# Last pair of a mixed decoder: keys and queries ahead of the router, two score and two transpose banks, scatters tied to steps

### What is the reference?

```python
# fifth block (h = 8 heads of 64)
q = (x @ Wq).reshape(B, Sq, h, d).transpose(0, 2, 1, 3)
k = (context @ Wk).reshape(B, -1, h, d).transpose(0, 2, 1, 3)
v = (context @ Wv).reshape(B, -1, h, d).transpose(0, 2, 1, 3)
scores = jnp.einsum('bhid,bhjd->bhij', q, k) * scale
attn = jax.nn.softmax(scores, axis=-1)
out = jnp.einsum('bhij,bhjd->bhid', attn, v)
return out.transpose(0, 2, 1, 3).reshape(B, Sq, h * d) @ Wo + bo
# sixth block
logits = xf @ Wr + br
topv, topi = jax.lax.top_k(logits, K)
gates = jax.nn.softmax(topv, axis=-1)
sel = jax.nn.one_hot(topi, E, dtype=jnp.int32).sum(1)
rank = jnp.cumsum(sel, axis=0) - sel
keep = (sel > 0) & (rank < cap)
# the kept rows of each expert are gathered; then per expert
h = jax.nn.gelu(jnp.einsum('ecd,edh->ech', xg, W1) + b1[:, None, :], approximate=False)
out = jnp.einsum('ech,ehd->ecd', h, W2) + b2[:, None, :]
# and added to their tokens, weighted by the gates
...
x = x + _L1_xattn_ref(_layernorm(x, axis=-1), ctx_768, ...)
x = x + _L1_ffn_ref(_layernorm(x, axis=-1), ...)
```

### What does the change do?

Three things change in the call with n absent and q present. In `mixer(3, 2, None)` TensorE does the keys, the transposes of the normalised rows and the queries before the router's transposes and the router, and ScalarE copies in the same order. In the last call (`at.lone`) the scores and the transposes take turns in two banks each, the scores of a unit are made one unit ahead, the four value blocks are made in a row right behind the first scores, and the projection has a bank of its own and runs two steps later; the rank matmuls follow the values, and VectorE does the comparison and the choice of experts before the first maximum and the ranks and places before the second. GpSimd waits before each tile's two scatters for one more finished unit. Other calls keep their order.

```diff
--- before.py
+++ after.py
@@ -48,7 +48,7 @@
 END_STEPS = 5
 HEAD_STEPS, TAIL_STEPS, CROSS_STEPS = 47, 5, 22
 ACT_STEPS = 2 * UNITS
-CROSS_SLOTS = 36
+CROSS_SLOTS = 38
 ROUTED_EARLY = 43
 VALUE_COPIES = (0, 1, 6, 8)
 
@@ -173,6 +173,14 @@
     if p is not None:
         return p + 1, p, 0 if q is None else q
     return (0, 0, 0) if q is None else (PAIRS, PAIRS, q)
+
+
+class CrossBanks:
+
+
+
+    def __init__(self, lone, score, tr, out):
+        self.lone, self.score, self.tr, self.rows, self.out = lone, score, tr, out[0], out[1]
 
 
 class Arena:
@@ -333,7 +341,15 @@
     bank_head, bank_score, bank_tr, bank_av = pt[0], pt[1], po[0], po[1]
     x_banks, z_banks = (pt[0], pa[0], pa[1], pa[2]), (pa[0], pa[2], pt[0], pt[1])
     proj_banks, xp_bank = (pa[3], pt[0]), pa[1]
+    def cross_banks(p, n):
+
+        if p is None and n is None:
+            return CrossBanks(True, lone_score, lone_tr, (lone_out, lone_out))
+        return CrossBanks(False, (bank_score, bank_score), (bank_tr, bank_tr), (bank_tr, bank_score))
+
+    lone_values = (po[1], pa[2], pa[3], po[0])
     value_banks, route_banks, route_bank = (po[1], po[1], po[0], po[0]), (pa[2], pa[3]), pa[2]
+    lone_score, lone_tr, lone_out = (pt[1], pt[0]), (po[0], pa[3]), pa[2]
     dt_banks, late_banks = (pa[3], pa[0], pa[1], pa[2]), (po[0], po[1], pt[0], pt[1])
 
 
@@ -585,6 +601,8 @@
             pool.wait_ge(places_ready, places)
             pool.wait_ge(xf_kept, end // TT + 1)
             for i in range(first, end):
+                if places == 1:
+                    pool.wait_ge(av2_done, 16 * (PAIRS - 1) + i + 1)
                 for k in range(2):
                     nc.gpsimd.indirect_dma_start(
                         out=rows_to, out_offset=bass.IndirectOffsetOnAxis(ap=into[k][:, i:i + 1], axis=0), in_=hst[:, i, :], in_offset=None,
@@ -812,6 +830,13 @@
                 step.passed(stepped)
                 a_(past_start(dA[i % len(dA)]), past_start(steps16[i % 2]), ACT.Copy, scale=-1.0 / DECAY_STEPS, bias=DECAY_TOP).then_inc(da_ready, 1)
 
+            at = cross_banks(p, n)
+            drain = 2 if at.lone else 0
+
+            def value_out(m, banks):
+                act.wait_ge(v2_done, TT * q + m + 1)
+                nc.scalar.copy(vv[:, m, :], banks[m][:, :]).then_inc(v2_out, 1)
+
             def cross(i):
 
                 if i % 2 == 0 and 1 <= i // 2 <= 16:
@@ -821,22 +846,23 @@
                     if u >= 2:
                         act.wait_ge(pT_done, 16 * q + u - 1)
                     for b in range(2):
-                        last = a_(pexp[u % 2][:, b, :], bank_score[:, b * S:(b + 1) * S], ACT.Exp, bias=nm[:, u % 4, b:b + 1], scale=SCALE,
+                        last = a_(pexp[u % 2][:, b, :], at.score[u % 2][:, b * S:(b + 1) * S], ACT.Exp, bias=nm[:, u % 4, b:b + 1], scale=SCALE,
                                   accum_out=sm[:, tile, h0 + 2 * b:h0 + 2 * b + 1])
                     last.then_inc(pexp_ready, 1)
-                if i in VALUE_COPIES:
-                    m = VALUE_COPIES.index(i)
-                    act.wait_ge(v2_done, TT * q + m + 1)
-                    nc.scalar.copy(vv[:, m, :], value_banks[m][:, :]).then_inc(v2_out, 1)
-                if i % 2 == 1 and 0 <= (i - 3) // 2 < 16:
-                    u = (i - 3) // 2
+                if i in (0, 2) and at.lone:
+                    for m in range(i, i + 2):
+                        value_out(m, lone_values)
+                if i in VALUE_COPIES and not at.lone:
+                    value_out(VALUE_COPIES.index(i), value_banks)
+                if i % 2 == 1 and 0 <= (i - 3 - drain) // 2 < 16:
+                    u = (i - 3 - drain) // 2
                     act.wait_ge(pT_done, 16 * q + u + 1)
                     if u >= 2:
                         act.wait_ge(av2_done, 16 * q + u - 1)
-                    nc.scalar.copy(pT[u % 2], bank_tr[:, :].rearrange("p (b i) -> p b i", b=4)).then_inc(pT_out, 1)
-                if i % 8 == 3 and i >= 11:
-                    act.wait_ge(at2T_done, 4 * q + (i - 11) // 8 + 1)
-                    nc.scalar.copy(at2T, bank_tr[:, :].rearrange("p (k t) -> p k t", k=QC)).then_inc(at2T_out, 1)
+                    nc.scalar.copy(pT[u % 2], at.tr[u % 2][:, :].rearrange("p (b i) -> p b i", b=4)).then_inc(pT_out, 1)
+                if i % 8 == 3 + drain and i >= 11:
+                    act.wait_ge(at2T_done, 4 * q + (i - 11 - drain) // 8 + 1)
+                    nc.scalar.copy(at2T, at.rows[:, :].rearrange("p (k t) -> p k t", k=QC)).then_inc(at2T_out, 1)
 
             if p is not None:
                 step.at(ACT_STEPS * p + 2)
@@ -897,14 +923,14 @@
                     a_(soft_e[:, half], soft_e[:, half], ACT.Exp, scale=-1.0).then_inc(soft_e_ready, 1)
                 z_half(2)
                 z_half(3)
-            if q is not None:
+            routed = LATE_X if q is not None and n is not None else 0
+            if routed:
                 for s in range(2):
                     late(s, xrT[:, :, s * S:(s + 1) * S], route_banks[s])
             if n is not None:
                 for k, half in enumerate(halves):
                     act.wait_ge(soft_u_ready, 2 * n + k + 1)
                     a_(soft_l[:, half], soft_d[:, half], ACT.Ln).then_inc(soft_ready, 1)
-            routed = LATE_X if q is not None else 0
             if p is not None:
                 for k in range(4):
                     late(routed + k, kT[:, k, :], late_banks[k])
@@ -916,6 +942,9 @@
             if p is not None:
                 for k in range(4):
                     late(routed + 6 + k, qT[:, k, :], late_banks[(6 + k) % 4])
+            if n is None:
+                for s in range(2):
+                    late((LATE if p is not None else 0) + s, xrT[:, :, s * S:(s + 1) * S], route_banks[s])
 
         ssm_and_cross(act, mixer)
         top_gates(NT - TT, NT, 2)
@@ -1188,14 +1217,12 @@
 
         def early_routing(i):
 
-            if i == 1:
+            if i == 0:
                 dve.wait_ge(logits_ready, PAIRS - 1)
                 compared(0, NT - TT)
-            if i == 3:
                 chosen(0, NT - TT)
-            if i == 5:
+            if i == 1:
                 ranked(0, NT - TT, 1)
-            if i == 7:
                 placed(0, NT - TT)
             if i == 9:
                 weighed(0, NT - TT, 1)
@@ -1319,7 +1348,7 @@
                 if i % 2 == 0 and i // 2 < 16:
                     u = i // 2
                     dve.wait_ge(s2_done, 16 * q + u + 1)
-                    step.after(v.tensor_reduce(mx[:, u % 4, :], bank_score[:, :].rearrange("p (b j) -> p b j", b=2), AX, ALU.max))
+                    step.after(v.tensor_reduce(mx[:, u % 4, :], at.score[u % 2][:, :].rearrange("p (b j) -> p b j", b=2), AX, ALU.max))
                     v.tensor_scalar(nm[:, u % 4, :], mx[:, u % 4, :], -SCALE, None, ALU.mult).then_inc(nm_ready, 1)
                 if i % 8 == 0 and i >= 8:
                     tile = i // 8 - 1
@@ -1327,13 +1356,13 @@
                     step.after(v.reciprocal(sm[:, tile, :], sm[:, tile, :]))
                     v.tensor_tensor(at2.rearrange("p (h d) -> p h d", h=QH), bank_av[:, :].rearrange("p (h d) -> p h d", h=QH),
                                     sm[:, tile, :].unsqueeze(2).broadcast_to([P, QH, QD]), ALU.mult).then_inc(at2_ready, 1)
-                if i % 8 == 3 and i >= 11:
-                    tile = (i - 11) // 8
+                if i % 8 == 3 + drain and i >= 11 + drain:
+                    tile = (i - 11 - drain) // 8
                     row_of = xst[:, bass.ds(q * TT + tile, 1), :].rearrange("p a d -> p (a d)")
                     dve.wait_ge(wo2_done, 4 * q + tile + 1)
                     if tile == 0:
                         dve.wait_ge(xc_ready, q + 1)
-                    v.tensor_tensor(row_of, bank_score[:, 0:D], row_of, ALU.add).then_inc(wo2_out, 1)
+                    v.tensor_tensor(row_of, at.out[:, 0:D], row_of, ALU.add).then_inc(wo2_out, 1)
 
             def drive(i):
 
@@ -1405,8 +1434,11 @@
                 elif n is not None:
                     head(i)
                 elif i:
+                    if i == 1:
+                        early_routing(0)
                     cross(i - 1)
-                    early_routing(i - 1)
+                    if i > 1:
+                        early_routing(i - 1)
             if q is not None:
                 cross(UNITS - 1)
             if p is not None:
@@ -1431,7 +1463,7 @@
                 hold(dve, xc_ready, p + 1)
                 statistics(rows)
             if q is not None:
-                cross(UNITS + 3)
+                cross(UNITS + 3 + drain)
                 dve.wait_ge(wo2_out, 4 * q + 4)
                 step.apart(v.tensor_tensor(xst[:, ts(q, TT), :], xst[:, ts(q, TT), :], wide(r_xo, TT), ALU.add))
             if p is not None:
@@ -1686,6 +1718,8 @@
             heads, tails, ends = begun(p, q)
             late_base = LATE * tails + LATE_X * ends
```

(84 more changed lines are left out.)

### What did one profiled run look like?

One profiled execution on the slowest core, in us unless ns is written; L12 is line 12 of the kernel. 1 busy time (PEld: TensorE's weight loads), 2 busy tenths in 40 slices (PEclk: granted clock), 3 DMA queues, 4 the chain that ended last, 5 costly groups with the idle time before them and its releaser, 6 DMA issues. The chain is left out here.

```text
span 2629.8 us, 31266 instructions
## 1 busy us (share of the span) xinstructions
PE 2168.8 (82%) x11024; PEld 1327.3 (50%) x11024; DVE 1634.4 (62%) x2717; ACT 1030.7 (39%) x1611; POOL 289.7 (11%) x332
## 2 busy tenths in 40 slices
PE   6999999999999988754668887977888778749994
PEld 4666666666666655431323344434444434536662
DVE  6555555555555566447999999999999952120002
ACT  1222222222222222115765867587668712212220
POOL 1111111111111111100000000010000002110005
PEclk8999999999999999867779987988899876559997
DMA  6000100010001000010110111111001120003333
GB/s 219 1 0 17 46 2 0 17 41 8 0 17 41 7 0 0 1 40 33 54 49 23 47 40 38 34 38 37 27 33 55 48 68 30 15 19 100 100 100 112
DMA packets 57469, 102.55 MB, mean 39 GB/s; under 512 B 7828, under 2 KB 39087, under 8 KB 56832
## 3 DMA queue, kind: packets, MB, share of 16 engines
q1 hardware_dynamic: 54272, 93.67, 10.8%
q0 software_dynamic: 3072, 7.28, 0.9%
HBM read 87.10 MB, written 14.94 MB: 39 GB/s over the span
## 5 line engine op out<-in xcount | busy, mean ns | idle before, releaser
L1788 PE MATMUL pa<-arena 128*128 128x512 f32 x512 | 306.4, 728 | 97.7 <-DVE arena L1363 97.5
L1355 DVE TENSOR_TENSOR_SCAN arena<-arena 128x1024 f32<-128x1024 f32 x128 | 292.3, 2284 | 8.4 <-ACT arena L813 8.0
L1576 PE MATMUL po<-arena 128*128 128x256 f32 x1024 | 230.1, 381 | 0.0
L1566 PE MATMUL pa<-arena 128*128 128x512 f32 x512 | 227.9, 598 | 0.8 <-ACT arena L661 0.8
L1788 PEld LDWEIGHTS pa<-arena 128*128 128x128 f32 x512 | 103.4, 221 | 228.8 <-DVE arena L1363 127.5
L676 ACT COPY arena<-po 128x512 f32<-128x512 f32 x64 | 37.5, 586 | 462.6 <-PE po L1531 462.6
L1576 PEld LDWEIGHTS po<-arena 128*128 128x128 f32 x1024 | 191.2, 189 | 31.9 <-issue 3.5
L528 POOL TENSOR_SCALAR arena<-arena 128x2 f32<-128x2 f32 (+1 forms) x92 | 27.5, 299 | 1602.4 <-DVE arena L1222 932.0
L797 ACT ACTIVATE arena<-arena 128x510 f32<-128x510 f32 x256 | 170.4, 716 | 59.1 <-DVE arena L1355 51.5
L1497 PE MATMUL po<-arena 128*128 128x128 f32 x492 | 94.0, 326 | 117.5 <-ACT arena L824 74.9
L1052 DVE TENSOR_TENSOR arena<-pa,arena 128x512 f32<-128x512 f32 x256 | 158.4, 681 | 25.9 <-PE pa L1511 25.0
(11 more groups left out here) (254 smaller groups left out, 3701.0 us busy)
## 6 DMA issues: line engine op xcount, KB each, us to landing
arena<-bc_rows SPq DMA_DIRECT2D x64, 512.0 KB, 4.4
arena<-in_L_ffn_W SPq DMA_DIRECT2D x16, 1024.0 KB, 7.3
arena<-in_L_attn_W SPq DMA_DIRECT2D x8, 1024.0 KB, 5.2
rows_to_experts<-arena SPq DMA_DIRECT2D x4, 1024.0 KB, 12.6
arena<-rows_to_experts SPq DMA_DIRECT2D x8, 512.0 KB, 8.5
rows_from_experts<-arena SPq DMA_DIRECT2D x8, 512.0 KB, 3.3
arena<-in_x SPq DMA_DIRECT2D x4, 512.0 KB, 6.8
arena<-in_rows SPq DMA_DIRECT2D x8, 256.0 KB, 3.2
```

The source lines that it names most:

```text
L1355: v.tensor_tensor_scan(h.rearrange(flat), decay.rearrange(flat), h.rearrange(flat), 0.0, ALU.mult, ALU.add).then_inc(scan_done, 1)
L1566: last = mm(pa[(i + 2) % 4][:, :], w1[:, k, ts(i, P)], yT[:, k, :], start=k == 0, stop=k == KC - 1)
L1576: last = mm(po[s][:, ts(i, D)], gT[:, c, ts(2 * s + i, P)], w2[:, c, :], start=c == 0, stop=c == FM - 1)
L1788: last = mm(pa[c][:, :], ident, uh[i % len(uh)][:, n, :], start=g == 0 and n == 0, stop=g == NS // NG - 1 and n == NG - 1)
```

### How fast was the old version?

| | |
|---|---|
| time, median of 3 runs | 2634.4 us (2625.34 to 2636.75) |
| profiled execution, its own time | 2631.68 us |
| its span | 2629.8 us |
| TensorE matmul busy | 2168.8 us (82%) |
| VectorE busy | 1634.4 us (62%) |
| ScalarE busy | 1030.7 us (39%) |
| GpSimd busy | 289.7 us (11%) |
| mean granted TensorE clock | 0.89 |

### What did the forecast say?

The prediction took TensorE and what it waits for as the bound in the last two mixer stages. It summed 8.6 us before the last stage and 23 us in it to 32 us, 2634 to 2602 us; forecast 2601 us, range 2578 to 2618.

### What happened to the run time?

Faster: a run takes 1.5% less time than it did.

| | before | after |
|---|---|---|
| time, median | 2635.57 us | 2594.45 us (2589.26 to 2597.52, 4 runs) |
| ratio to before | 1 | 0.9845, 95% interval 0.9822 to 0.9868 |
| span of the profiled execution | 2629.8 us | 2595.7 us |
| mean granted TensorE clock | 0.89 | 0.90 |

The account below looks back on a forecast made before the run.

Parts of the forecast that it names:

- Keys and queries ahead of the router: Before the last mixer stage: keys start once the last residual add frees its bank, not behind the router's transposes; 8.6 us gained.
- Gaps from the dense scatters: Last mixer stage: spacing the scatters over twelve units removes most of TensorE's 11.62 and 6.38 us gaps, about 15 us.
- A second score bank gives nothing: Regular units of the last mixer stage: TensorE is already full at clock 0.5, with 5.16 us per unit; no gain.
- Work held at 102.9 us with 10 us idle: Last mixer stage: 23 us net goes from 135.8 us, leaving 113 us, 10 us above TensorE's work of 102.9 us.
- side case: Last mixer stage: if denser work gets full clock longer, the stage drops well below 100 us, the time to about 2580 us.
- Values in a row and overlapped tile ends: Last mixer stage: values in one piece and overlapped ends of tiles give about 12 us more.
- routing: Last mixer stage: VectorE does routing arithmetic ahead of the first two maxima; estimated 4 us lost.

### Why was the prediction right in its sum and wrong in parts?

The main cause of the measured 41 us is the wait between the scatters. Added alone to the kernel before, it took the time from 2633.3 to 2611.4 us (22 us) and the last stage of the mixer part from 135.8 to 115.5 us. Taken out of the changed kernel, it brought the time from 2594.5 to 2619.6 us. The same 24 scatters let go in three dense groups of eight took 2613.0 us, so it is the length of the dense series that costs. Two other parts make up about the rest: the keys and queries ahead of the router gave 7 us alone, and the scores ahead with their shifted steps, taken out, cost 10 to 12 us.

- **Keys and queries ahead of the router, put at 8.6 us: right.** TensorE had stood 11.35 us for rows that only the router needs. The stretch went from 40.9 to 32.4 us; alone, the order gave 7.2 us of time (ratio 0.9970, interval 0.9953 to 0.9987). TensorE's work in it stayed (31.4 and 30.5 us).
- **Gaps from the dense scatters, put at 15 us of 18: right cause, too small.** Pacing alone gave 20.3 us in the stage: 14 us less idle time (32.8 to 18.8) and 6.3 us less TensorE work, as the mean granted clock went from 0.58 to 0.62. The sum had no term for the second part. The second part isn't bound to the missing gaps: with the dense series only let go later, 31.9 us stayed idle and the work was 97.0 us all the same.
- **"A second score bank gives nothing": this step failed.** The prediction took three matmul groups of 5.16 us together as a full TensorE. But in the kernel before each unit's transposes waited for its exponential: ScalarE ended at 2263.93 us, TensorE began to load their weights at 2263.98 us. With scores made one unit ahead, a unit at the clock of 0.5 went to 4.75 us: the next transposes start 1.76 us behind the start of the product with the values (2206.99 to 2208.75) and not 2.11 us (2261.88 to 2263.99 before). With the scores made in their own step again and the other engines' steps put back, the changed kernel went from 2594.5 to 2605.0 us (by the ratios 12 us).
- **Work held at 102.9 us with 10 us idle: this step failed.** The stage took 104.3 us and not 113. The same 324 matmuls cost 83.5 us, and 20.8 us stayed idle. The forecast had too much idle time vanish (23 us against 12.0 us) and too little work (nothing against 19.4 us). The clock was named only as a side case; in the sum it was the largest term of the stage, up to 19.4 of 31.4 us. A small part of the 19.4 us is overlap: a product and the next transposes run into each other now, and busy time counts that once. The granted clock went from 0.58 to 0.71. What raised it is not shown. Idle time alone does not order the runs: with 31.9 us idle (dense scatters later) the clock was 0.61 and with 32.8 us (before) 0.58; with 16.7 us (old steps in the changed kernel) it was 0.65 and with 20.8 us (changed) 0.71.
- **Values in a row and overlapped tile ends, put at 12 us; routing put at a loss of 4 us:** not settled one by one. All of the change beyond pacing gave 115.5 - 104.3 = 11.1 us in the stage, the second score bank included. At the first unit the product with the values waits 4.60 us for ScalarE, at 2197.48 us, behind VectorE's routing arithmetic. At each tile's end VectorE waits for the last product before it looks at scores that are already there: 7.66 us idle on ScalarE, 3.07 us on TensorE in the first tile, where 2.5 us of routing arithmetic stand in front of the maximum as well.

The forecast of 2601 us lay 6.6 us from the measured 2594.45. In part that is luck: in the last stage it had 11 us too much idle time vanish and 19.4 us too little work, and the two errors partly cancelled. The lower bound of its range, 2578 us, did allow for the clock.

What makes a long dense series hurt is not settled. What can be said: in the gaps VectorE and ScalarE wait for signals of TensorE that come up to 10 us behind the modelled end of its matmuls. The transfers themselves are not backed up. In the first gap of the kernel before (2226 to 2239 us) each scatter's packets take about half of its 1.28 us and leave the DMA engines idle for the rest (DMA view, busy tenths and GB/s in 40 slices):

```profile
DMA  0046004600560055008300830082009200910090
GB/s 0 0 164 240 0 0 176 227 0 0 189 214 0 0 214 189 0 0 290 114 0 0 290 114 0 0 302 101 0 0 328 76 0 0 365 38 0 0 378 25
DMA packets 488, 1.31 MB, mean 101 GB/s; under 512 B 168, under 2 KB 168, under 8 KB 488
```

A late instruction fetch was a candidate. The queues of the kernel before, from 2214 to 2250 us and then from 2250 to 2280 us, speak against it:

```profile
q0 software_dynamic: 1152, 2.92, 22.8%
```

```profile
q8 instruction: 1, 0.02, 0.3%
q14 instruction: 2, 0.02, 0.1%
```

No block of instructions arrives inside the gaps, and TensorE had resumed at 2249.59 us. The q8 block comes at 2250.6 us, 1.6 us behind the residual add at 2249.01 us; with paced scatters it comes at 2235.0 us, again 1.6 us behind the same add at 2233.38 us. So this block goes with the place in the program and was not held back by the series. The Trainium skill, Runtime: NRT & Kernel Launch, section Instruction fetch mechanics, says that an engine's instructions come in blocks of 16 KiB through a DMA queue while the previous ones run. The packet of q8 agrees in kind (0.02 MB at once on a queue of its own); the two of q14 are smaller, 0.02 MB together. The Trainium skill, Perfetto Trace Analysis, section Tensor Engine Instruction, says that the profiler estimates the end of a matmul and that its signal goes out only when PSUM has acknowledged the writes. So the traces here can't tell a late matmul from a late signal.

### What carries over to other kernels?

When several engines stop at once beside a long series of indirect transfers that nobody is waiting for, space the series or break it into groups: here 24 in a row cost 20 us, three groups of eight cost nothing. Count an instruction order that is shifted on one engine together with its partner on another; undoing one half (scores no longer ahead, ScalarE's copy still behind the next exponential) cost 40 us of time. A unit whose matmul groups add up to its length is not yet a full TensorE: look for what its first group waits for. And where TensorE works at two levels of its clock, don't hold its busy time fixed in the sum: here it fell by 19.4 us, and the idle time did not tell by how much. Before two traces are compared, see whether they enter the stretch at the same clock.

### What did the runs show of the hardware that was not expected?

- With 24 scatters at 1.28 us from one to the next, ScalarE and VectorE go on up to 10 us behind the modelled end of the matmuls that they wait for. The first such wait belongs to matmuls that end 13 to 15 us behind the first scatter, in four kernels; with eight scatters at the same spacing there is none. Their traffic is 101 GB/s meanwhile.
- With the change the granted clock over the same 324 matmuls went from 0.58 to 0.71 in the mean (levels of 1.2 and 2.4 GHz), and their busy time from 102.9 to 83.5 us. From 2200.23 to 2214.49 us the changed kernel's TensorE is busy all the time, with a granted clock of 0.50.
- With the same code up to the values, executions entered them at different levels of the clock: two matmuls of 512 columns took 1.13 us in the changed kernel and in the one with the old steps, and 2.07 us in the ones without pacing and without scores ahead. From the first scores to the first product with the values that made 17.5 and 25.9 us. This may be a part of the spread of a single kernel (2589.26 to 2597.52 us for the changed one) and of the differences of a few us between a trace and the median.
